# An attention and mixture-of-experts kernel: query normalisation on ScalarE, one store a pair of batches, and dispatch and expert blocks in one stage

**Profile.** One profiled execution on the slowest core, in us unless ns is written; L12 is line 12 of the kernel. 1 busy time (PEld: TensorE's weight loads), 2 busy tenths in 40 slices (PEclk: granted clock), 3 DMA queues, 4 the chain that ended last, 5 costly groups with the idle time before them and its releaser, 6 DMA issues. The chain is left out here.

```text
span 4847.0 us, 104716 instructions
## 1 busy us (share of the span) xinstructions
PE 3880.9 (80%) x34578; PEld 2964.0 (61%) x34579; DVE 3529.1 (73%) x5415; ACT 2403.6 (50%) x3575; POOL 2784.4 (57%) x2174
## 2 busy tenths in 40 slices
PE   3749999989989998999998800885169999999945
PEld 2426777767767776777776700774147776777734
DVE  4947778778877887888775263345779888888957
ACT  1325555545555554555554113332147777777743
POOL 2557777767767776777772134334635555555532
PEclk9869999999999999999999955997589999999966
DMA  5256798888887897888875536555344444444410
GB/s 208 84 138 141 148 168 156 151 149 159 156 157 150 156 164 143 156 164 159 162 142 88 194 113 175 137 145 145 107 125 128 125 118 126 116 126 124 113 42 26
DMA packets 1405382, 664.64 MB, mean 137 GB/s; under 512 B 1227169, under 2 KB 1334305, under 8 KB 1400462
## 3 DMA queue, kind: packets, MB, share of 16 engines
q1 hardware_dynamic: 1376702, 617.09, 59.2%
q0 software_dynamic: 9216, 22.03, 1.5%
q10 hardware_dynamic: 19008, 19.40, 1.2%
HBM read 188.99 MB, written 146.01 MB: 69 GB/s over the span
## 5 line engine op out<-in xcount | busy, mean ns | idle before, releaser
L1860 POOL TENSOR_TENSOR b_pTl<-b_pe,b_pTh 125x1344 f16<-125x1344 f32 x192 | 540.2, 2813 | 484.2 <-ACT b_pTh L1919 460.6
L111 PE MATMUL a_pa<-a_pTh,a_ch 125*128 125x224 f16 x3072 | 797.5, 260 | 3.4 <-DMA a_pTl<-a_pl 3.2
L112 PE MATMUL a_pa<-a_pTl,a_ch 125*128 125x224 f16 x3072 | 796.4, 259 | 0.0
L113 PE MATMUL a_pa<-a_pTh,a_cl 125*128 125x224 f16 x3072 | 796.4, 259 | 0.0
L820 POOL TENSOR_TENSOR a_ksq<-a_kb 125x512 f32<-125x512 f32 x384 | 474.2, 1235 | 343.5 <-DVE a_kb L753 275.4
L837 POOL TENSOR_TENSOR a_kb<-a_kb,a_rk 125x512 f32<-125x512 f32 x384 | 538.9, 1403 | 68.8 <-POOL a_rk L831 34.6
L692 ACT ACTIVATE a_pr<-a_pr,a_nmax 112x1500 f32<-112x1500 f32 x256 | 395.8, 1546 | 368.0 <-DVE a_nmax L771 367.9
L785 DVE SCALAR_TENSOR_TENSOR a_pl<-a_pr,a_inv,a_ph 112x1500 f16<-112x1500 f32 x256 | 498.9, 1949 | 46.7 <-ACT a_ph L699 45.8
L1965 DVE TENSOR_REDUCE b_mx<-b_ps 112x3 f32<-112x1500 f32 x256 | 439.0, 1715 | 96.7 <-PE b_ps L2042 95.3
L699 ACT ACTIVATE a_ph<-a_pr,a_inv 112x1500 f16<-112x1500 f32 x256 | 395.5, 1545 | 224.0 <-DVE a_inv L780 224.0
L771 DVE CUSTOM_DVE_ANT_0 a_pr<-a_ps,a_mask 112x1500 f32<-112x1500 f32 x256 | 439.0, 1715 | 78.1 <-PE a_ps L113 60.4
(11 more groups left out here) (381 smaller groups left out, 10911.5 us busy)
## 6 DMA issues: line engine op xcount, KB each, us to landing
b_ks<-b_kn SPq DMA_DIRECT2D x768, 93.8 KB
scratch_cT<-a_cT SPq DMA_DIRECT2D x64, 768.0 KB, 5.5
b_cT<-scratch_cT SPq DMA_DIRECT2D x32, 1536.0 KB
a_ctx<-ctx SPq DMA_DIRECT2D x128, 360.0 KB
scratch_yd<-e_y SPq DMA_DIRECT2D x88, 256.0 KB
scratch_xd<-q_zero ACTq DMA_DIRECT2D x4, 4736.0 KB
scratch_oT<-a_ot SPq DMA_DIRECT2D x32, 448.0 KB, 9.4
m_oT<-scratch_oT SPq DMA_DIRECT2D x16, 896.0 KB
```

Of the source, the lines that this page charges most:

```text
L111: nc.tensor.matmul(out, a_hi, b_hi, start=start, stop=False)
L112: nc.tensor.matmul(out, a_hi, b_lo, start=False, stop=False)
L113: return nc.tensor.matmul(out, a_lo, b_hi, start=False, stop=stop)
L1860: nc.gpsimd.tensor_tensor(pTl[:, n % 2, :, 0:RP], pe_[:, n % NP], pTh[:, n % 2, :, 0:RP], ALU.subtract).then_inc(s["l_pool"], 1)
```

**Old kernel.**

- median of 3 runs: 4845.54 us (4841.5 to 4850.21)
- profiled execution: 4849.14 us
- its span, from the first instruction to the last: 4847.0 us
- granted clock of TensorE, mean: 0.904
- busy, share of the span: PE 80%, DVE 73%, POOL 57%, ACT 50%

**Task.**

```python
x = x + L0_xattn(layernorm(x), ctx)      # q, k, v with bias; 16 query and 4 key heads of 128; rms norm of q and k per head
x = x + L0_ffn(layernorm(x))             # experts, below
x = x + L1_xattn(layernorm(x), ctx)      # int8 fake quantization of activations and weights
x = x + L1_ffn(layernorm(x))             # int4 fake quantization, 256 -> 1024 -> 256
```

```python
scores = sigmoid(x @ gate_w)                        # 32 experts in 4 groups; the 2 best groups stay
weights, selected = top 6 of them, weights scaled to sum 1
d = (silu(xs @ w_gate[e]) * (xs @ w_up[e])) @ w_down[e]   # for each token and each of its 6 experts; 256 -> 176 -> 256
shared = (silu(x @ sw_gate) * (x @ sw_up)) @ sw_down      # every token; 256 -> 352 -> 256
out = sum over the 6 of d * weight + shared
```

**Modification.**

- Query stage: the normalisation goes from DVE to ACT, as one activation with scale rs and bias -mean x rs (the bias is a new DVE operation on one column); xn gets two buffers. The square becomes 16 ACT operations of 128 columns, each of which also sums its columns, and DVE's reduction goes. The zero tile is 18,944 columns wide; the four zero-fill transfers stand behind the weight copies on ACT and write 37,888 contiguous bytes a partition each. The orders of the steps on ACT and DVE change.
- First attention: `ot` holds a pair, and is stored once a pair, contiguously; ACT's first write of a pair waits for the store of the last pair.
- Routing: rows for the shared expert are kept once, with their features in another order (strided reads on POOL); each expert gets at least one block; two memsets of `be` go.
- Dispatch and blocks become one stage. The memset of all weights becomes three small ones on POOL. There are three staging buffers, and gate and up weights are loaded with two whole rows to a partition. The 14 shared units (7 blocks, two halves) come first on PE, while POOL scatters; with each unit the weights of two experts are loaded and converted, and the last four experts with the units after. The two halves of a shared block are summed in PSUM, copied and stored once. Transposed loads of later shared blocks and stores of shared results are issued by ACT. DVE makes the low halves of the shared units, POOL those of the rest. SP waits for the whole scatter before the first expert block's load. PE waits, in the first 32 expert blocks (four written-out groups of 8), for the weights of each expert; five groups are a loop, and two blocks remain.
- Second query stage: one shared result to load and add a tile.

```diff
-        zero = a.sb("q_zero", [128, 2 * H], F16)
+        zero = a.sb("q_zero", [128, NBX * BT // 512 * 2 * H], F16)
...
             act.wait_ge(w_in, 16)
             for c in range(KC):
                 nc.scalar.activation(wqh[:, c, :], wst[:, c, :], ACT.Copy, scale=WS).then_inc(w_hi, 1)
+            act.wait_ge(zeroed, 1)
+            for n in range(4):
+                cols = NBX * BT // 512 * 2 * H
+                part = io.xd[0:NBX * BT, :].rearrange("(p b) d -> p (b d)", p=128)[:, n * cols:(n + 1) * cols]
+                act.dma_start(part, zero[:]).then_inc(empty, 16)
...
+            def normalise(t, k, _):
+                wait(act, xT_done, t - 1)
+                act.wait_ge(nb_ready, t + 1)
+                nc.scalar.activation(xn[:, k], xt[:, k, :], ACT.Identity, scale=rs[:], bias=nb[:]).then_inc(xn_ready, 1)
...
-                nc.scalar.activation(qq[:, k], qb[:, k], ACT.Square).then_inc(q_sq, 1)
+                for h in range(NH):
+                    act.wait_ge(q_biased, 4 * t + h // 4 + 1)
+                    cols = slice(h * HD, (h + 1) * HD)
+                    nc.scalar.activation(qq[:, k, cols], qb[:, k, cols], ACT.Square,
+                                         accum_out=ss[:, k, h:h + 1]).then_inc(q_sq, 1)
...
-            pipeline(act, NT, [(split_x, 1), (square, 0), (split_q, -2)])
+            pipeline(act, NT, [(normalise, 2), (split_x, 1), (split_q, -2), (square, 0)])
...
-            pipeline(dve, NT, [(variance, 2), (bias, 0), (sum_squares, -1), (split_x, 1), (split_q, -2),
-                               (normalise, 2)])
+            pipeline(dve, NT, [(variance, 2), (bias, 0), (sum_squares, -1), (shift, 2), (split_x, 1), (split_q, -2)])
...
+                sp.dma_start(io.oT[ds(pair, 1)].rearrange("a p n h q -> p (a n h q)"),
+                             ot[:].rearrange("p n h e q -> p (n h e q)")).then_inc(stored, 16)
...
+                    if n == 0 and par == 0:
+
+                        wait(act, stored, 16 * half)
```

More of the change, by code:

```diff
@@ L653, in send @@
                     load_q(tile)
-                else:
+                elif of_two(tile)[0] == 1:
                     store(tile)
@@ L1340, in blocks_phase, with tokens_of, rows_of, blocks @@
         block = ctx.enter_context(nc.Block())
+        def tokens_of(tile):
+            u, k, half = tile
+            if isinstance(u, int) and u < NSH:
+                return u // 2, u // 2 % 2, u // 4
+            return u - NBS, 1 - k, half + k - (NBS + 1) // 2
+        def rows_of(v):
+            if isinstance(v, int) and v < NBS:
+                return (NBX + v) * TC
+            return (v - NBS) * TC
+        def blocks(eng, turn, high):
+            for u in range(-high, NSH + 6):
+                turn((u, u % 2, u // 2))
+            pairs = (NU - high - NSH - 6) // 2
+            with eng.Fori(0, pairs) as i:
+                turn((2 * i + NSH + 6, 0, i + NSH // 2 + 3))
+                turn((2 * i + NSH + 7, 1, i + NSH // 2 + 3))
+            for u in range(NSH + 6 + 2 * pairs, NU + LAG):
+                turn((u, u % 2, u // 2))
@@ new lines, in _, with turn @@
+            for n in range(XR):
+                sp.wait_ge(sent[n], 16 * TOPK * (NT // XR))
+            for u in (NSH, NSH + 1):
+                load_x(sp, gate, (u, u % 2, u // 2))
+            def turn(tile):
+                u = tile[0]
+                early = isinstance(u, int)
+                if early and u < NSH:
+                    return
+                if exists(later(tile, 2), NU):
+                    load_x(sp, gate, later(tile, 2))
+                for e in experts_at(u):
+                    weights(e)
+                behind = later(tile, -LAG)
+                if exists(behind, NU) and not (early and behind[0] < NSH):
+                    store_y(sp, gate, behind)
@@ L1375, in low, with turn @@
                                         ALU.subtract).then_inc(s["h_lo"], 1)
-            pipeline(pool, NS, [(low, 0)])
+            def turn(tile):
+                u = tile[0]
+                if isinstance(u, int) and u < NSH:
+                    return
+                if exists(tile, NU):
+                    low(tile)
+            for t, k in SENDS:
+                scatter(t, k)
+            for n in range(XR):
+                pool.wait_ge(sent[n], 16 * TOPK * (NT // XR))
+            blocks(pool, turn, 0)
@@ new lines, in take, with turn @@
+            def take(tile):
+                u, k, half = tile
+                if isinstance(u, int) and u < NSH and u % 2 == 0:
+                    return
+                _, vk, vhalf = tokens_of(tile)
+                dve.wait_ge(s["down_done"], u + 1)
+                wait(dve, y_out[vk], 16 * vhalf)
+                nc.vector.tensor_copy(yb[:, vk], pd[vk][:]).then_inc(s["y_ready"], 1)
+            dve.wait_ge(s["cleared"], 1)
+            def turn(tile):
+                u = tile[0]
+                if isinstance(u, int) and 1 <= u <= NSH:
+                    low(u - 1)
+                for e in experts_at(u):
+                    low_weights(e)
+                if exists(tile, NU):
+                    product(tile)
+                if exists(later(tile, -LAG), NU):
+                    take(later(tile, -LAG))
+                if isinstance(u, int) and 2 <= u < 2 + TOPK:
+                    weigh(u - 2)
```

441 lines of the change are left out of this document (225 added, 216 removed).

**Predicted.** PE bounds first attention and blocks but idles 192 us in dispatch; terms -55 - 5 - 95 - 7 = -162 take 4849.1 to 4687, less 3.6: 4684 us. Own range 4650 to 4716; 8 in 10, 4625 to 4768.

**After the run.** Run time went down by 2.8%.

The changed kernel takes 4710.93 us (median of 4 runs, 4705.79 to 4721.38), the kernel before 4847.86 beside it; the ratio is 0.9722, with a 95% interval of 0.9706 to 0.9738. That is 137 us less, where 162 were forecast; 4710.93 lies in the range of 4625 to 4768. The profiled execution took 4708.63 us, its span 4706.5.

A forecast was written before the change was run, and what follows sets the result against it.

The forecast's parts named there:

- pace: Query stage: time per tile between 9.3 and 12.0 us, taken as 10.7, the middle.
- the third tile's load: Query stage: this load stands behind the zero-fill's long pieces, adding 3 us to the sum.
- 7.6 us of cover: First attention: time from a store's issue to ACT's next write; hides a 6.1 us landing, so single buffer costs 0.
- the length of the scatter: Dispatch and blocks: POOL's 96 indirect transfers take 134.8 us as in the old trace, ending at 2961.
- the second rival: Whole kernel: the cover is thinner, gain only 10 to 130 us; chance 0.28.
- So the first expert block waits for the scatter: Dispatch and blocks: units, about 105 us, fit inside the scatter's 136; PE's first expert block at about 2970.
- the rival's, SP's queue: Dispatch: 148 SP issues at 1.40 us take 207, first block at 3054, kernel 4768; within a rival of chance 0.28.
- the two signs that the forecast named against itself: Expert blocks: PE's first expert block over 20 us from forecast, or the pace of units following SP's issues.
- waits by expert cost nothing: Expert blocks: per-expert waits cost nothing, as ACT and DVE are busy only 124 and 136 of 336 us.
- that rival's three ways: Dispatch and blocks: slowest scatter, 4718; shared units not hidden, 4735; SP at its slow pace, 4768; chance 0.28 together.
- the port that DVE and GpSimd share: Scatter: by the skill's rule DVE's work lengthens it towards -61; the forecast kept the row's short 945 ns price.
- Taking no gain: Expert blocks: no gain counted for four written-out groups, though the fetch rule would save 3.63 us at three edges, -11.

The follow-up runs named there:

- one square: Changed kernel with the square as one ACT operation of 2048 columns and DVE's per-head reduction back; 4771.72 us in one run.
- narrow rows behind: Changed kernel with the zero-fill in 1 KB rows from the narrow tile, still behind the weight copies; 4742.35 us in one run.
- three other executions of the same stage: Kernels with the changed expert stage unaltered (wide zero-fill first, 1 KB zero-fill rows, square in one operation); stage 473.3, 473.0, 476.8 us.
- without scatter: Changed kernel with POOL's 96 indirect transfers left out, expert blocks computing on rows of zeros; 4671.89 us in one run.
- six row buffers: Changed kernel with six row buffers for four and a unit's row load issued ahead of its weights; 4738.43 us, ratio 0.9766.
- one tile under way: Changed kernel with POOL waiting, before each tile's six indirect transfers, until the previous tile's have landed; 4726.84 us, ratio 0.9750.
- a pause each second tile: Changed kernel with three late experts' weights issued ahead and POOL draining before every second tile; 4707.52 us, ratio 0.9699.
- the late experts alone: Changed kernel with SP issuing three of the last four experts' weights before waiting for the scatter; 4707.39 us, ratio 0.9710.

**Why the prediction was right.**

**Query stage, right in sum; the pace in part by luck.** Start 24.8 for 25; pace (186.0 - 24.8) / 15 = 10.75 for 10.7; from the last split to the end 35.0 for 36 + 3. Two parts of the reasoning were off and met: the third tile's load cost about 7 us at the second tile (17.3 less 10.3), not 3 at the end, and the pace behind it was 10.3. The 10.7 was the middle of two bounds, and neither of the engines behind them set the pace: PE had 136.58 / 16 = 8.5 us a tile and ACT, with pieces of 0.29 us, 131 / 16 = 8.2. The chain from engine to engine sets it, as the run with one square shows. At the start the forecast named the place and the size of the pieces together; the run with narrow rows behind shows that the size is the larger part.

**Attention, right.** The stores landed in 4.2 us at the median:

```profile
DMA to landing us min/median/max: 3.6/4.2/4.7
```

It is under the 7.6 us of cover, so the single buffer cost nothing. At the end the last store is issued at 2598.07 and the next stage's first load at 2602.87, 4.8 later, where it was 10.1.

**Dispatch and blocks: the sign right, the size off, -63.8 for -95, and what the first expert block waits for was partly wrong.** By the three other executions of the same stage (473.0 to 476.8) the gain is even less, 50 to 54. The 31 us that are missing are 16.3 up to the first expert product (171.0 us into the stage, forecast 149 + 5.9), 8.7 in the four blocks with late experts, 5.9 in the 69 blocks after (3.725 us each, forecast 3.64) and 0.6 at the end. Of the 16.3, 11.9 lie ahead of PE's first matmul of an expert block (160.7 for 148.8) and 4.4 between it and its product. Three steps failed.

The first is the length of the scatter, which was carried over from the earlier trace rows as if nothing beside it had changed: it became 148.6 us for 134.8. I had the sign of it in the earlier trace rows, issues 1.39 us apart, and filed it under the second rival as a pace that "passed". The runs without scatter and with pauses show that it passes when POOL pauses, and PE's timelines that it holds up PE as well as SP. That is a loss which the old stage could not show: PE had no work in it.

The second is "So the first expert block waits for the scatter". The units and their weights were put at about 105 us, inside the scatter's 136. They need 118 without the scatter beside them, and beside it SP's last weights go out at 156, so that SP never stands for the scatter. The path is the rival's, SP's queue, at a price far under the rival's. It is plainer in other kernels: with one square the last transfer is issued 152.2 us into the stage, the last weights at 166.4 and the load of the first expert block at 167.1; with six row buffers it is 157.6, 180.0 and 180.8. Only where POOL pauses often does SP stand for the scatter for long, 27.7 us with one tile under way and 10.9 with a pause each second tile. Of the two signs that the forecast named against itself, the first stayed away (PE's first expert block came 11.9 us late, with 20 allowed), and the second, units that follow SP's issues, came true in part.

The third is "waits by expert cost nothing": PE's wait for weights cost nothing indeed, but ACT's and SP's order did, a late expert's landing ahead of a silu, 23.3 us for 14.6, and 18 to 19 once three of the four were issued earlier.

That the whole lies inside the forecast's own range, 4650 to 4716, is in part luck: the query stage, the second query stage and the second attention gave 11 us more than their terms, and the gain of 137 us is only 7 above the 130 at which the second rival, the thinner cover, begins. Two of that rival's three ways, a longer scatter and SP's slow pace, are what happened, in a milder form.

On the port that DVE and GpSimd share, in the Trainium skill (SBUF — State Buffer, section "SBUF: two separate sides"): with DVE converting weights beside the units throughout, the median transfer took 942 ns, before 945. The trace does not show that rule at work here; the row was the right side to take.

On the written-out groups, PE's stop between the first two, and the longest at an edge of the loop:

```profile
2966.89 0.39 PE L111 MATMUL e_pab<-e_xb,wg 128*128 128x256 f16 x1 [2.14 <-issue]
...
3087.62 0.39 PE L111 MATMUL e_pab<-e_xb,wg 128*128 128x256 f16 x1 [4.01 <-issue]
```

From 2960 to 3080, over written-out groups and the first turn of the loop, instructions are fetched (packets, MB, share):

```profile
q8 instruction: 10, 0.16, 0.6%
```

From 3082 to 3205, with the loop's edges in it, the queues that fetch instructions have no row, so none is fetched.

From product to product, the three edges between written-out groups took 7.0, 7.9 and 8.1 us, the four of the loop from 54 on 9.1, 9.0, 7.0 and 8.7, against 3.06 inside. So 4.6 of the 5.4 us over 3.06 remain without a branch. By the rule on instruction fetch (Runtime: NRT & Kernel Launch, section "Instruction fetch mechanics", in the Trainium skill) the three edges would have saved 11 us in all; against the mean of the four at the loop they saved 3 x (8.4 - 7.6) = 2.4, and in the twelve other kernels 2.3 to 5.4. No fetch is lost at the loop's edges here, so it isn't the rule's mechanism that is seen. Taking no gain was near.

**Second query stage, -11.6 for -7.** Sixteen additions went, and with them the waits for the second load ahead of them. The kernels above, in which this stage is the same code, took 168 to 173 us, so the size of what lies beyond -7 is not settled; the same holds for the -3.3 of the second attention, which the change doesn't touch (1136 to 1145 in these runs).

What stays open is what PE, SP and ACT share with POOL's issues. The spacings are close to multiples of 0.70 us in the long stretches (0.70, 1.40, 2.10, 2.80), POOL itself isn't held up, and 2 or 3 transfers under way are enough. The load of the transfer engines and the loading of instructions are ruled out by the kernel with six row buffers. No run here shows the shared thing.

**What to carry to other kernels.**

When a stage is laid under another, its engines get a neighbour that the old trace never showed them with: a price from a trace holds for the company that it was measured in, and an odd spacing in a row, even of an idle queue, is worth a rival with a high chance. A wait that stands in order ahead of other work (a load that waits for products ahead of weights, weights ahead of a silu) costs what stands behind it, so prefetches go ahead of the waits of the next phase. Where two chains run side by side, read on the queue that joins them for which one it stands, if for any, before a length is taken from one of them. Contiguous pieces can be worth more for the engine that issues a transfer than for the transfer.

**What was not expected of the hardware.**

- POOL's indirect transfers, issued every 1.25 us without a pause, spaced SP's issues by 1.40 us in place of 0.47 and PE's matmuls by up to 2.80 in place of 0.11 to 0.21. In the ten kernels whose POOL had no such pauses, the first slow issue that is not behind a transposed load came 18.6 to 23.5 us after the first transfer. Seven pauses of 3.6 us in the mean, after every 12 transfers (15 us), left 4 issues of SP that far apart, three of them behind transposed loads, where the changed kernel had 28 and the late experts alone 24. POOL's own transfers stayed at 942 to 945 ns.
- An issue of a 4.7 MB transfer took ACT 0.7 us at the median with pieces of 37,888 bytes, and 12.0 us with pieces of 1 KB.
- Short activations that also sum their columns (112x128) follow each other by 0.29 us on ACT: the 191 ns read of the accumulator overlaps the next one.
- Between written-out groups of blocks PE stops nearly as long as at an edge of the loop; in both, the numbers of the experts are loaded there.
